# Fetching a last round of weights into idle buffers, and splitting dense layers by samples, in a CIN ranking tower

## The diff under test

The first 17 pieces of weights of the last octet each get a place of their own in buffers whose last reader is done (`last_homes`), fetched at four moments: three pieces at SyncE's step 120; six pieces at step 126, together with the first two dense layers' weights, which now go into `cw0` and `x0t`; eight pieces after the last tile's denominators. The last three pieces use the ring, once the octet before is done. The dense layers are split by samples: 448 (octets 0 to 13) are taken within steps 128 (first layer), 129 (second) and 130 (third), the other 64 at the end. The 16 rows of dense context become rows 100 to 115 of the first of four chunks of `zt`, in place of a fifth matmul.

```diff
@@ -22,6 +22,8 @@
 PARTS = GROUPS + 1
...
+EARLY = OCT_ROWS * (OCTS - 2)
+LAST_HOMES = PIECES - CW1_RING
@@ -123,20 +125,30 @@
...
-        zt = sb("zt", [HG, 4, B])
+        zt = sb("zt", [HG + DENSE, 4, B])
...
         spare = e1[0][:, :, :, :].rearrange("p b i g -> p (b i g)")
-        w1 = spare[0:HG, 0:4 * H1].rearrange("p (c n) -> p c n", c=4)
-        w1d = spare[0:DENSE, 4 * H1:5 * H1]
-        w2 = spare[:, 5 * H1:5 * H1 + 4 * H2].rearrange("p (c n) -> p c n", c=4)
-        at = 5 * H1 + 4 * H2
-        h1t = spare[:, at:at + 4 * B].rearrange("p (c n) -> p c n", c=4)
-        dense_t = spare[0:DENSE, at + 6 * B:at + 7 * B]
-        y_sb = spare[0:1, at + 7 * B:at + 8 * B]
-        h2t = spare[:, at + 4 * B:at + 6 * B].rearrange("p (c n) -> p c n", c=2)
+        h1t = spare[:, 0:4 * B].rearrange("p (c n) -> p c n", c=4)
+        h2t = spare[:, 4 * B:6 * B].rearrange("p (c n) -> p c n", c=2)
+        w1 = cw0[0:HG + DENSE, :, :].rearrange("p c j -> p (c j)")[:, 0:4 * H1].rearrange("p (c n) -> p c n", c=4)
+        w2 = x0t[:, :, :].rearrange("p c q -> p (c q)")[:, 0:4 * H2].rearrange("p (c n) -> p c n", c=4)
+        y_sb = inv_bc[0:1, :, :].rearrange("o b g -> o (b g)")[:, 0:B]
+
+        def piece_of(flat, j):
+            return flat[0:HG, j * PIECE * G1:(j + 1) * PIECE * G1].rearrange("p (c j) -> p c j", j=G1)
+
+        early_homes = [piece_of(rows[:, :, :].rearrange("p f k -> p (f k)"), 0),
+                       piece_of(rows_i[:, :, :, :].rearrange("p i h q -> p (i h q)"), 0),
+                       piece_of(emb[:, :, :].rearrange("p t f -> p (t f)"), 0)]
+        first_layer_homes = [piece_of(x0_pad[i][:, :], j) for i in range(2) for j in range(2)]
+        first_layer_homes += [piece_of(ways[i][:, :, :, :].rearrange("p w t f -> p (w t f)"), 0) for i in range(2)]
+        late_homes = [piece_of(vt[:, :, :].rearrange("p i q -> p (i q)"), 0),
+                      piece_of(diag[:, :, :, :, :].rearrange("p h i k f -> p (h i k f)"), 0)]
+        spare_homes = [piece_of(spare[:, 6 * B:], j) for j in range(6)]
+        last_homes = early_homes + first_layer_homes + late_homes + spare_homes
...
@@ -241,6 +254,7 @@
...
+            sp.dma_start(zt[HG:HG + DENSE, 0, :], dram["dense_t"]).then_inc(loads_in, 16)
...
@@ -260,24 +274,44 @@
...
-            total = PIECES * OCTS
+            def fetch_last(lo, hi):
+                for i in range(lo, hi):
+                    sp.dma_start(last_homes[i], dram["cw1"][:, i * PIECE:(i + 1) * PIECE, :]).then_inc(last_in[i], 16)
+
+            ringed = PIECES * (OCTS - 1)
             fetched = 0
             for n in range(1, TILES + 1):
                 spread_inverse(n - 1)
-                for k in range(fetched, pieces_by(n) + CW1_RING):
+                if n == TILES - 8:
+                    sp.wait_ge(rows_split, 2 * BLOCKS)
+                    sp.wait_ge(emb_turned, BLOCKS)
+                    sp.wait_ge(vt_turned, BLOCKS)
+                    sp.wait_ge(ways_ready, OCTS)
+                    sp.wait_ge(wd_spread, 2 * OCTS)
+                    fetch_last(0, len(early_homes))
+                if n == TILES - 2:
+                    sp.wait_ge(res_done, TILES)
+                    sp.wait_ge(weighed0, TILES)
+                    sp.dma_start(w1[0:HG, :, :], dram["w1"][0:4 * HG, :].rearrange("(c p) n -> p c n", p=HG)).then_inc(mlp_in, 16)
+                    sp.dma_start(w1[HG:HG + DENSE, 0, :], dram["w1"][4 * HG:4 * HG + DENSE, :]).then_inc(mlp_in, 16)
+                    sp.dma_start(w2, dram["w2"].rearrange("(c p) n -> p c n", p=P)).then_inc(mlp_in, 16)
+                    fetch_last(len(early_homes), len(early_homes + first_layer_homes))
+                for k in range(fetched, min(ringed, pieces_by(n) + CW1_RING)):
                     fetch_cw1(k)
-                fetched = pieces_by(n) + CW1_RING
+                fetched = min(ringed, pieces_by(n) + CW1_RING)
+            sp.wait_ge(vsel_ready, TILES)
+            sp.wait_ge(args1_done, NI * TILES)
+            fetch_last(len(early_homes + first_layer_homes), LAST_HOMES - len(spare_homes))
             sp.wait_ge(pooled_done, PARTS * (TILES - 1))
-            sp.dma_start(w1, dram["w1"][0:4 * HG, :].rearrange("(c p) n -> p c n", p=HG)).then_inc(mlp_in, 16)
-            sp.dma_start(dense_t, dram["dense_t"]).then_inc(mlp_in, 16)
-            sp.dma_start(w1d, dram["w1"][4 * HG:4 * HG + DENSE, :]).then_inc(mlp_in, 16)
-            sp.dma_start(w2, dram["w2"].rearrange("(c p) n -> p c n", p=P)).then_inc(mlp_in, 16)
-            for k in range(fetched, total):
-                fetch_cw1(k)
+            fetch_last(LAST_HOMES - len(spare_homes), LAST_HOMES)
+            for k in range(PIECES * OCTS - CW1_RING, PIECES * OCTS):
+                need(sp, z1_done, ringed)
+                lo = k % PIECES * PIECE
+                sp.dma_start(cw1[k % CW1_RING][:, :, :], dram["cw1"][:, lo:lo + PIECE, :]).then_inc(cw1_in[k % CW1_RING], 16)
...
-        LOADS = 16 * (1 + 3 * GROUPS + 1 + 2 + 3)
+        LOADS = 16 * (1 + 3 * GROUPS + 1 + 2 + 4)
@@ -495,6 +529,14 @@
...
+            def relu_h1(m, lo, hi):
+                act.wait_ge(h1_done, (H1 // P if lo else 0) + m + 1)
+                act.activation(h1t[:, m, lo:hi], wide[:, m, lo:hi], ACT.Relu, bias=b1[:, m:m + 1]).then_inc(h1_ready, 1)
+
+            def relu_h2(m, lo, hi):
+                act.wait_ge(h2_done, (H2 // P if lo else 0) + m + 1)
+                act.activation(h2t[:, m, lo:hi], wide[:, m, lo:hi], ACT.Relu, bias=b2[:, m:m + 1]).then_inc(h2_ready, 1)
+
...
+                if n == TILES + 1:
+                    relu_h2(0, 0, EARLY)
+                    relu_h2(1, 0, EARLY)
...
+                if n == TILES:
+                    relu_h1(0, 0, EARLY)
+                    relu_h1(1, 0, EARLY)
...
+                if n == TILES:
+                    relu_h1(2, 0, EARLY)
...
+                if n == TILES:
+                    relu_h1(3, 0, EARLY)
...
@@ -585,12 +637,10 @@
...
             for m in range(H1 // P):
-                act.wait_ge(h1_done, m + 1)
-                act.activation(h1t[:, m, :], wide[:, m, :], ACT.Relu, bias=b1[:, m:m + 1]).then_inc(h1_ready, 1)
+                relu_h1(m, EARLY, B)
             for m in range(H2 // P):
-                act.wait_ge(h2_done, m + 1)
-                act.activation(h2t[:, m, :], wide[:, m, :], ACT.Relu, bias=b2[:, m:m + 1]).then_inc(h2_ready, 1)
-            act.wait_ge(y_done, 1)
+                relu_h2(m, EARLY, B)
+            act.wait_ge(y_done, 2)
...
@@ -693,11 +743,19 @@
...
-                pe.wait_ge(cw1_in[k % CW1_RING], 16 * (k // CW1_RING + 1))
+                if o < OCTS - 1:
+                    weights = cw1[k % CW1_RING]
+                    pe.wait_ge(cw1_in[k % CW1_RING], 16 * (k // CW1_RING + 1))
+                elif i < LAST_HOMES:
+                    weights = last_homes[i]
+                    pe.wait_ge(last_in[i], 16)
+                else:
+                    weights = cw1[k % CW1_RING]
+                    pe.wait_ge(cw1_in[k % CW1_RING], 16 * (PIECES * (OCTS - 1) // CW1_RING + 1))
...
@@ -735,6 +793,24 @@
...
+            def mlp_h1(m, lo, hi):
+                cols = slice(m * P, (m + 1) * P)
+                for c in range(4):
+                    rows_c = slice(0, HG + DENSE if c == 0 else HG)
+                    last = pe.matmul(wide[:, m, lo:hi], w1[rows_c, c, cols], zt[rows_c, c, lo:hi], start=c == 0, stop=c == 3)
+                last.then_inc(h1_done, 1)
+
+            def mlp_h2(m, lo, hi):
+                for c in range(H1 // P):
+                    last = pe.matmul(wide[:, m, lo:hi], w2[:, c, m * P:(m + 1) * P], h1t[:, c, lo:hi],
+                                     start=c == 0, stop=c == H1 // P - 1)
+                last.then_inc(h2_done, 1)
+
+            def mlp_y(lo, hi):
+                for c in range(H2 // P):
+                    last = pe.matmul(bank_r[0:1, lo:hi], w3[:, c:c + 1], h2t[:, c, lo:hi], start=c == 0, stop=c == H2 // P - 1)
+                last.then_inc(y_done, 1)
+
...
+                if n == TILES + 1:
+                    pe.wait_ge(h1_ready, H1 // P)
+                    mlp_h2(0, 0, EARLY)
+                    mlp_h2(1, 0, EARLY)
+                if n == TILES + 2:
+                    pe.wait_ge(h2_ready, H2 // P)
+                    pe.wait_ge(inv1_ready, TILES)
+                    mlp_y(0, EARLY)
...
+                if n == TILES:
+                    pe.wait_ge(mlp_in, 48)
+                    pe.wait_ge(exp1_ready, NI * TILES)
+                    pe.wait_ge(z_kept, z_kept_before(OCTS))
+                    mlp_h1(0, 0, EARLY)
+                    mlp_h1(1, 0, EARLY)
                 if prev:
                     pool1(n - 1, 0)
+                if n == TILES:
+                    mlp_h1(2, 0, EARLY)
                 z1_at(1)
...
+                if n == TILES:
+                    mlp_h1(3, 0, EARLY)
...
@@ -801,23 +895,14 @@
...
-            pe.wait_ge(mlp_in, 64)
```

(25 more changed lines are left out.)

## What the kernel has to compute

```python
def _cin(inputs, params):                      # inputs: 512 x 40 x 32
    res, outs = inputs, []
    for wq, wk, wv, cw in params:              # two layers, 40 and 200 columns in, 200 out
        x0_wk, x0_wv, xi_wq = inputs * wk, inputs * wv, res * wq
        phi = jnp.einsum('bfk,bgk->bkfg', x0_wk, xi_wq)
        alpha = jax.nn.softmax(phi, axis=2)
        x = alpha * jnp.transpose(x0_wv, (0, 2, 1))[:, :, :, None]
        x = x.reshape(Bb, Kk, -1)
        out = jnp.einsum('bkc,cj->bjk', x, cw[0])
        outs.append(out)
        res = out
    return jnp.concatenate(outs, axis=1).sum(axis=-1)    # 512 x 400

h = jnp.concatenate([z, dense_ctx], axis=1)              # 512 x 416
h = jnp.maximum(h @ W_top1 + b_top1, 0.0)                # 512 x 512
h = jnp.maximum(h @ W_top2 + b_top2, 0.0)                # 512 x 256
y = h @ W_top3                                           # 512 x 1
```

## The kernel as it stood

| what | value |
|---|---|
| time before, median of 3 runs | 2795.68 us (2788.31 to 2797.04) |
| the profiled execution's own time | 2785.66 us |
| its span | 2783.9 us |
| PE busy over the span | 2617.7 us (94%) |
| VectorE, ScalarE, GpSimd busy | 72%, 66%, 68% |
| last denominators of tile 127 on their way through DRAM | 2686.23 to 2691.57 us |
| last of the four normalisations of tile 127 ends | 2702.95 us |
| pieces of the last octet, with the waits between them | about 2708.5 to 2746.1 us |
| dense layers, from the first matmul to the copy of y | 2747.71 to 2782.3 us |

### Its profile

One profiled execution on the slowest core, in us unless ns is written; L12 is line 12 of the kernel. 1 busy time (PEld: TensorE's weight loads), 2 busy tenths in 40 slices (PEclk: granted clock), 3 DMA queues, 4 the chain that ended last, 5 costly groups with the idle time before them and its releaser, 6 DMA issues.

```text
span 2783.9 us, 89650 instructions
## 1 busy us (share of the span) xinstructions
PE 2617.7 (94%) x40592; PEld 1978.7 (71%) x40592; DVE 1998.2 (72%) x1698; ACT 1834.5 (66%) x2138; POOL 1905.3 (68%) x984
## 2 busy tenths in 40 slices
PE   1599999999999999999999999999999999999966
PEld 1477777777777777777777777777777777777742
DVE  0387877678777787677778787767778787777640
ACT  0377777676767777677767777677667777677630
POOL 6878777676767878676667878666666767676400
PEclk9899999999999999999999999999999999999976
DMA  1011232232323233232323333322323333233332
GB/s 35 12 60 57 67 93 81 83 92 83 96 83 93 84 100 88 75 96 83 92 75 96 95 89 92 93 77 81 100 80 85 91 91 90 86 92 92 88 108 78
DMA packets 136297, 231.94 MB, mean 83 GB/s; under 512 B 16635, under 2 KB 103483, under 8 KB 135916
## 3 DMA queue, kind: packets, MB, share of 16 engines
q1 hardware_dynamic: 130796, 223.56, 27.3%
q0 software_dynamic: 5120, 2.63, 0.6%
HBM read 213.02 MB, written 13.11 MB: 81 GB/s over the span
## 4 chain that ended last, share of the span: by engine, by line
PE 76%; DVE 7%; DMA 6%; ACT 6%; POOL 3%; issue 3%; ACTq 0%; POOLq 0%
PE bank_r L631 18%; PE wide L647 18%; PE bank_r L658 13%; PE bank_q L671 10%; PE wide L622 6%; DVE e L393 4%; ACT e L489 4%; PE bank_z L700 3%; DMA inv_bc<-inverse 3%; PE bank_q L679 2%; DMA inverse<-inv 2%; PE bank_q L688 2%; POOL rows L291 1%; DVE inv L439 1%; ACT bank_i L496 1%
## 5 line engine op out<-in xcount | busy, mean ns | idle before, releaser
L393 DVE TENSOR_TENSOR e<-e,bank_i 128x2000 f32<-128x2000 f32 x512 | 1145.8, 2238 | 519.0 <-ACT bank_i L496 519.0
L489 ACT ACTIVATE e<-wide 128x1600 f32<-128x1600 f32 x640 | 963.8, 1506 | 308.8 <-PE wide L647 305.8
L647 PE MATMUL wide<-xr,diag 32*128 32x200 f32 x10240 | 616.1, 354 | 28.7 <-ACT e L489 12.3
L631 PE MATMUL bank_r<-cw,x0t 128*128 128x200 f32 x3328 | 633.5, 341 | 3.3 <-ACT x0t L510 3.3
L631 PEld LDWEIGHTS bank_r<-cw,x0t 128*128 128x128 f32 x3328 | 555.2, 190 | 64.2 <-issue 60.2
L647 PEld LDWEIGHTS wide<-xr,diag 32*128 32x128 f32 x10240 | 421.4, 184 | 214.6 <-issue 111.7
L658 PE MATMUL bank_r<-e,consts 128*32 128x200 f32 x10240 | 511.2, 336 | 4.1 <-ACT res L529 3.5
L342 POOL TENSOR_TENSOR x_pad<-x_pad,ways 128x1600 f32<-128x1600 f32 x128 | 462.3, 3612 | 1.5 <-DVE x_pad L447 1.5
L305 POOL TENSOR_TENSOR diag<-wd,consts 128x1280 f32<-128x1280 f32 x128 | 307.0, 2399 | 227.3 <-PE wide L647 226.9
L671 PE MATMUL bank_q<-e,vsel 128*32 128x200 f32 x8192 | 452.3, 339 | 10.3 <-ACT stage L539 8.2
L496 ACT COPY bank_i<-inv_bc 128x400 f32<-128x400 f32 x512 | 254.6, 497 | 308.5 <-DMA inv_bc<-inverse 166.1
(11 more groups left out here) (64 smaller groups left out, 1798.3 us busy)
## 6 DMA issues: line engine op xcount, KB each, us to landing
inv_bc<-inverse SPq DMA_DIRECT2D x512, 200.0 KB, 3.2
cw<-in_cw SPq DMA_DIRECT2D x320, 312.5 KB
inverse<-inv SPq DMA_DIRECT2D x128, 100.0 KB
rows<-in_tbl,ids_sb POOLq DMA_INDIRECT x160
cw<-in_cw SPq DMA_DIRECT2D x1, 1200.0 KB, 6.3
e<-in_w SPq DMA_DIRECT2D x1, 800.0 KB
e<-in_w SPq DMA_DIRECT2D x1, 512.0 KB
consts<-in_consts SPq DMA_DIRECT2D x1, 156.0 KB, 2.2
```

What stands on the lines that cost most here:

```text
L393: dve.tensor_tensor(part, part, inv_ps.unsqueeze(1).to_broadcast([P, NI, 2 * G1]), ALU.mult).then_inc(norm1_ready, 1)
L489: act.activation(e1[n % 2][:, :, i, :], wide[:, :, 0:2 * G1], ACT.Exp).then_inc(exp1_ready, 1)
L631: last = pe.matmul(res_ps, x0t[:, c, :], cw0[:, c, :], start=c == 0, stop=c == TCHUNKS - 1)
L647: last = pe.matmul(wide[:, b, h * G1:(h + 1) * G1], diag[at_b, h, i, :, :].rearrange("p k f -> p (k f)"), xr[n % 2][at_b, h, :], start=Tru ...
```

## Forecast, written ahead of the run

Up to tile 127 PE bounds the kernel; in the tail PE waits. There 37.6 + 34.6 + 1 = 73 us become 1 + 6.8 + 6.4 + 1.7 + 9 + 4.5 = 29 us, 44 less: 2752 us, range 2740 to 2768.

## Measured

Faster: a run takes 1.5% less time than it did.

The changed kernel takes 2750.86 us (median of 4 runs, 2746.16 to 2755.16) against 2794.56 us before (4 runs, 2788.31 to 2797.04): a ratio of 0.9852, 95% interval 0.9838 to 0.9865, or 38 to 45 us less. Its profiled execution took 2751.9 us, with a span of 2750.1 us.

What follows compares the result with a forecast made beforehand.

Steps and rivals of the forecast that it cites:

- the pieces: Last octet, weights in place: 20 pieces at 0.34 us each cost 6.8 us, where they took 37.6 us before.
- The early second layer: Dense layers in the tail: the second layer's 448 samples stand on the path with 6.4 us.
- the third: Dense layers in the tail: the third layer's 448 samples stand on the path with 1.7 us.
- The waits around the folding of the last two groups: End of the tail: folding the last two groups keeps about 4.5 us of waits.
- the first dense layer in step 128: First layer for 448 samples, 12.7 us, falls where PE waits in step 128; 1 us of it on the path.
- the late samples at 9 us: 64 samples at the end: 52 matmuls bound by weight loads, 6.3 us; 9 us with activations and the copy of y.
- the clock to the end: PE kept busy from 2687 us should hold full clock; half clock after 2703 us would give back some 20 us.
- the queue's delay: Risk: 3.2 MB issued in step 126 stand ahead of tile 126's denominators and may cost up to 5 us.
- The sum: Whole tail: 73 us become 29 us, 44 us less, so the kernel takes 2752 us.

## Afterwards

### Why the prediction was right in its time, and what it had wrong

**The cause of the gain.** Before, the 20 last pieces of weights came through three buffers. They took 37.6 us, at a mean clock of 0.54: PE was idle 18.1 us, nearly all of it in 18 waits of 0.2 to 2.2 us for a refill, and its matmuls between them ran mostly at half clock (1.2 GHz). Seven refills, 3.6 to 4.8 us each from the end of a piece to the landing of the weights that follow in its buffer, stand on the chain that ended last. Then dense layers over all 512 samples followed. With the weights in idle buffers the pieces take 7.01 us in one run of 160 instructions. With these places, and the dense layers whole, the kernel took 2760.45 us; with the layers split, and the ring kept, 2772.93 us; the kernel before beside both of them 2791.15 us. With both it took 2750.86 us, the kernel before beside it 2794.56 us. So the places, the main cause, come with 30.7 us less, the split with 18.2 and both with 43.7.

In the traces the tail from tile 125's reciprocal falls by 27.7 us with the places, by 14.5 with the split and by 36.4 with both: 5.8 us less than the sum. Most of that is a third part of the change, which all of these kernels have: the 16 rows of dense context went into the first chunk in place of a fifth matmul per group. In the trace of the kernel before, the first of the four groups of the first dense layer is, on the chain that ended last (start us, us, what):

```profile
2747.71 6.18 PE wide L809 x8
2753.89 1.05 PE wide L810 x2
```

The fifth matmul is the 1.05 us, 4.2 us for the four groups, and that saving is counted twice where the two tails are added. As an estimate, then, the places by themselves are worth 23.5 of the 27.7 us; no run kept the fifth matmul. The other 1.6 us may be the clock, which is argued and not shown: the waits for refills leave it at half, the whole dense layers behind them then start there (6.18 us for eight instructions that take 3.63 us in the next group), and either cure takes some of that away.

**Right: the pieces.** Forecast 6.8 us from 0.34 us for eight instructions at full clock; measured 7.01 us. The early second layer, forecast 6.4 us, took 6.21 us; the third, 1.7 us, took 0.94 us of the chain, as the folding of the first CIN layer's sums shares its end. The waits around the folding of the last two groups, forecast 4.5 us, come to 4.1 us (2725.76 to 2728.66 and 2735.68 to 2736.92 us).

**Nearly right: the first dense layer in step 128.** The 448 early samples' first layer, put beside tile 127's pooling, was to cost 1 us of the path, and the stage to the end of that pooling grew by 2.1 us (21.1 to 23.2). The matmuls held the clock in that step, but not from its start: at 2704.47 us, after a wait of PE of 2.34 us, sixteen pooling instructions took 1.51 us where they take 0.81 us at full clock, and eight dense ones took 4.22 us where the next eight took 3.21 us.

**Wrong: the late samples at 9 us, and the clock to the end.** The 64 samples left for the end took 11.6 us (2736.92 to 2748.50 us). The term was 0.12 us for each of 52 matmuls bound by their weight loads, 6.3 us, and 2.7 us for the activations and the copy; the matmuls took 9.8 us and the rest 1.8. At full clock the 0.12 us hold: two activations that follow eight matmuls each stand 0.94 us apart, 0.118 us for one. The next stand 1.71 us apart, 0.214 us for one, because the clock fell to half in the middle. So the size of a matmul was right, and the step that failed is that PE, kept busy, would hold the full clock to the end.

**Wrong: the queue's delay left out of the sum.** The 3.2 MB issued in step 126 (six pieces and the weights of the first two dense layers) were named as a risk of up to 5 us and entered the sum at nothing. SyncE issued them from 2654 to 2660 us, then two pieces for the ring, 0.6 MB, by 2664 us, and the DMA activity of the kernel after, in 40 slices of 2.8 us from 2640 us, shows them draining:

```profile
DMA  1321288866651381034017600056664530000000
GB/s 24 111 107 29 83 242 253 214 231 234 245 230 42 112 234 74 0 115 110 12 37 213 183 23 0 0 174 226 242 251 156 205 135 6 0 0 0 0 0 1
```

From slice 6 to 12, 2654 to 2673 us, over 210 GB/s flow, about 4.6 MB: the 3.2 and 0.6 MB and the rest of tile 125's denominators on their way back. The denominators of tile 126 were issued at 2668.79 us, and their write landed at 2676.30 us, 3 us after that was through: 7.51 us instead of 2.49. The 3.2 MB alone, at 235 GB/s (the mean of these slices), would have been through at 2668 us, as an estimate, so what was issued just before and behind them counts too. The stage between the reciprocals of tiles 126 and 127 grew by 5.9 us (20.3 to 26.2), 5.0 by the wait and 0.9 as more matmuls behind it ran at half clock. With the six pieces issued one step later the write took 2.50 us, the stage 21.0 us, and the tail was 3.9 us shorter; that kernel took 2747.27 us beside 2791.15 us of the kernel before, a ratio that does not stand apart from the change's. No run issued the write on another queue, so whether the order in the queue or the load of the engines delayed it is not shown apart. The order agrees with the Trainium skill, DMA: Bandwidth & Descriptors, section on queues, rings and completion order: on each DMA engine descriptors are taken in the order of the ring, and SyncE has one row of rings.

**The sum.** The forecast was 44 us less, 2752 us; measured were 43.7 us less, 2750.86 us. The traces show only 36.4 us in the tail, 42.6 us of gain from tile 127's reciprocal on and 6.2 us of loss before it. So the agreement to 1 us owes something to chance. The rest lies in the times of before: its two profiled executions took 2785.66 and 2788.63 us, under the medians of its timed runs (2794.56 and 2791.15 us), while the change's profiled 2751.9 us is 1 us from its median. Beside the median of 2791.15 us the gain is 40.3 us. Where the timed runs of before spend the other 2.5 to 9 us no trace here shows, and it stays open.

### What to carry to other kernels

In a tail where the engine waits for refills of a short ring, count the latency per round: seven rounds of about 5 us, a refill and the eight instructions behind it, cost more here than the whole dense layers, and buffers whose last reader is done can hold the weights instead. A refill on the chain that ended last is not PE's idle time: look at both. Before issuing a large prefetch, find the next small transfer on the same queue that is on the path, and divide all the megabytes ahead of it, those of the old code too, by the rate that the trace shows: with 3.8 MB issued in the 15 us before it the write took 5 us more, with 2.0 MB nothing. Two cures do not add when they share a part: take each alone, and look for what both hold, here the fifth matmul.

### What the runs showed of the hardware that was not expected

The clock fell while PE was fully busy. Busy time by stretch of the kernel after, in slices of 2 us in the late dense matmuls of 64 columns:

```profile
2736.00:2738.00 2.00, 1.62 (x14) 1.51 (x14) 0.00 (x0) 0.23 (x2) 0.00 (x0) 1.00 0.00 0
2738.00:2740.00 2.00, 2.00 (x15) 2.00 (x14) 0.00 (x0) 0.63 (x2) 0.00 (x0) 0.68 0.00 0
2740.00:2742.00 2.00, 2.00 (x12) 2.00 (x11) 0.00 (x0) 0.31 (x1) 0.00 (x0) 0.50 0.00 0
```

PE and its weight loads are busy 2.00 of 2 us from 2738 us on, and the granted clock goes from 1.00 to 0.50, that is from 2.4 to 1.2 GHz. The kernel with the six pieces fetched a step later does the same (1.00, then 0.81 and 0.50, with 2.00 of 2 us busy). The kernel with whole dense layers, in matmuls of 512 columns, keeps 1.00 from 2740 to 2760 us with 14.47 of 20 us busy. So the share of busy time in the profile did not tell which of the two would keep the clock. The one that lost it had short matmuls bound by their weight loads (PEld busy 2.00 of 2 us, against 5.30 of 20 us in the other); whether the short columns or the loads decide, no run here tells apart. The Trainium skill, TensorE: Matmul & The Clock Gate, Part 1, says that "the default state is throttled, and activity releases the throttle". The idle stretches of these traces agree with that (half clock after the waits of step 128 and of the refills), the fall amid a busy share of 100% could not have been read from the busy column.
